# The second score product of an attention with the same 128-row stationary as the first

**Profiler page.** The page is one execution under the profiler, slowest core; times in us unless marked ns, Lnnn a source line. Parts: engine busy times, 40 slices in busy tenths (PEclk is TensorE's granted clock), DMA queues, the critical chain, the costliest instruction groups (busy, mean ns, idle before and its releaser), DMA issues.

```text
span 741.6 us, 10903 instructions
## 1 busy us (share of the span) xinstructions
PE 653.0 (88%) x3673; PEld 523.2 (71%) x3673; DVE 400.2 (54%) x997; ACT 254.0 (34%) x452; POOL 135.3 (18%) x206
## 2 busy tenths in 40 slices
PE   4979738899979999799999799997299889899996
PEld 3939627657765778558865699997047558699996
DVE  5969795843346343456556422223735728567663
ACT  1030104555436555454431023332010240355662
POOL 2040370200000000001010345552100102211110
PEclk9999969999999999899999599999599999899999
DMA  7400000220000600010043189991500000112201
GB/s 201 147 2 0 1 0 0 86 71 1 1 1 0 184 0 0 0 58 1 1 155 93 43 270 357 358 355 51 154 1 0 1 0 2 43 43 86 71 14 35
DMA packets 42055, 53.52 MB, mean 72 GB/s; under 512 B 6693, under 2 KB 32754, under 8 KB 41897
## 3 DMA queue, kind: packets, MB, share of 16 engines
q1 hardware_dynamic: 39362, 46.45, 19.9%
q0 software_dynamic: 2400, 6.56, 2.5%
q10 hardware_dynamic: 260, 0.09, 0.1%
HBM read 48.53 MB, written 4.56 MB: 72 GB/s over the span
## 4 chain that ended last, share of the span: by engine, by line
PE 76%; DVE 15%; ACT 3%; DMA 2%; issue 2%; POOL 0%; DVEq 0%; SPq 0%; ACTq 0%
PE ps L1463 9%; PE ps L1714 8%; PE ps L1318 8%; PE ps L1571 6%; PE ps L1580 6%; PE ps L1442 5%; PE ps L1452 5%; PE ps L1727 4%; PE ps L1441 4%; PE ps L1311 4%; PE ps L1422 4%; PE ps L1304 3%; PE ps L1622 3%; PE ps L1405 2%; DVE oh_src L748 1%
## 5 line engine op out<-in xcount | busy, mean ns | idle before, releaser
L917 DVE CUSTOM_DVE_ANT_0 big<-ps,logc 125x628 f32<-125x628 f32 x60 | 48.7, 812 | 92.4 <-PE ps L1442 92.4
L1318 PE MATMUL ps<-oh_src,oh_dst 125*125 125x314 bf16 x425 | 66.6, 323 | 25.5 <-DVE oh_dst L750 25.5
L1318 PEld LDWEIGHTS ps<-oh_src,oh_dst 125*125 125x125 bf16 x425 | 62.1, 150 | 29.6 <-DVE oh_dst L750 14.5
L575 ACT ACTIVATE big<-big,gneg 125x628 f32<-125x628 f32 x60 | 49.2, 819 | 92.6 <-POOL gneg L438 92.6
L1463 PE MATMUL ps<-vs,big 125*125 125x64 f32 x600 | 77.2, 276 | 0.0
L1463 PEld LDWEIGHTS ps<-vs,big 125*125 125x125 f32 x600 | 69.9, 188 | 7.8 <-ACT big L582 6.3
L613 ACT ACTIVATE big<-ps,b_moe 128x128 f32<-128x128 f32 x100 | 28.6, 368 | 77.6 <-PE ps L1571 77.6
L1082 DVE COPY big<-ps 128x256 f32<-128x256 f32 x25 | 10.6, 425 | 72.5 <-PE ps L1580 56.5
L1441 PE MATMUL ps<-parts 128*125 128x314 f32 x120 | 49.5, 412 | 0.0
L438 POOL TENSOR_TENSOR gneg<-gmax,minus_one 125x1 f32<-125x1 f32 x60 | 13.8, 229 | 194.2 <-DVE gmax L917 194.2
L1442 PE MATMUL ps<-parts 64*125 64x314 f32 x120 | 48.5, 404 | 0.0
(11 more groups left out here) (346 smaller groups left out, 1220.0 us busy)
## 6 DMA issues: line engine op xcount, KB each, us to landing
ring<-in_moe_w SPq DMA_DIRECT2D x18, 512.0 KB, 5.5
spare<-in_moe_w SPq DMA_DIRECT2D x16, 512.0 KB, 5.8
ring<-in_ffn_w SPq DMA_DIRECT2D x24, 256.0 KB, 3.2
gw<-in_moe_w SPq DMA_DIRECT2D x8, 512.0 KB, 5.5
gw<-in_gw SPq DMA_DIRECT2D x3, 1024.0 KB
rows<-in_rows SPq DMA_DIRECT2D x1, 2375.0 KB
logc<-in_moe_w SPq DMA_DIRECT2D x4, 512.0 KB
big<-in_moe_w SPq DMA_DIRECT2D x4, 512.0 KB
```

The costliest lines, as they stand in the source:

```text
L575: act.activation(probs[n % 3], probs[n % 3], ACT.Exp, bias=gneg[:, n:n + 1], accum_out=gden[:, n:n + 1]).then_inc(S("g_exp"), 1)
L917: dve.tensor_tensor_reduce(out=halves(probs[n % 3]), in0=pair(2 * (n % 2), TP), in1=halves(logc[:, n % NT, :]), scale=0.125, scalar=-3.0e3 ...
L1318: ins = mm(ps[0:TP, t, 0:HALF], oh_dst[:, u, t * TP:(t + 1) * TP], oh_src[:, u, 0:HALF], start=first, stop=last, skip_group_check=not (fir ...
```

**Old kernel.**

| | before |
|---|---|
| median of 3 runs | 739.9 us (736.81 to 742.07) |
| profiled execution | 743.66 us |
| its span | 741.6 us |
| PE busy | 653.0 us (88%) |
| PE weight loads busy | 523.2 us (71%) |
| DVE busy | 400.2 us (54%) |
| ACT busy | 254.0 us (34%) |
| POOL busy | 135.3 us (18%) |
| granted TensorE clock, mean | 0.942 |

**Reference program.**

```python
for i in range(L):                       # L = 3
    q = (x @ Wq[i] + bq[i]).reshape(N, H, Dh)   # N = 625, H = 4, Dh = 64
    k = (x @ Wk[i] + bk[i]).reshape(N, H, Dh)
    v = (x @ Wv[i] + bv[i]).reshape(N, H, Dh)
    score = jnp.einsum('ehd,ehd->eh', q[dst], k[src]) / np.sqrt(Dh)
    m = jax.ops.segment_max(score, dst, num_segments=N)
    ex = jnp.exp(score - m[dst])
    alpha = ex / jax.ops.segment_sum(ex, dst, num_segments=N)[dst]
    out = jax.ops.segment_sum(alpha[:, :, None] * v[src], dst, num_segments=N)
    x = out.reshape(N, H * Dh) + x @ Ws[i] + bs[i]
    ...
```

**Patch.** The second product takes the whole 128-row stationary of the first, so that q's low part meets k's low part too unless that is zero: the 64 rows of k's low part that face q's low part are filled with zeros. Each head gets a 128-row buffer for it; two of the four are new and share their place with a buffer of a later stage. GpSimd fills the zeros once, before the first layer, and TensorE waits for that ahead of the first layer's projection. VectorE writes k's low part to the same 64 rows as before, in the head's own buffer.

```diff
--- before.py
+++ after.py
@@ -140,14 +140,17 @@
         def T(name):
             return sb(name, [128, NC2, NP])
 
-        x_R, n_R, mix_R, h_R, y_R = [R(k) for k in ("x_R", "n_R", "mix_R", "h_R", "y_R")]
+        x_R, n_R, mix_R, h_R = [R(k) for k in ("x_R", "n_R", "mix_R", "h_R")]
+        with nc.sbuf_tensor("low_parts", [128, 2, NP], F32R) as low_parts:
+            pass
+        y_R = R("y_R")
 
 
 
         with nc.sbuf_tensor("parts", [128, 2 * GH + 2, NP], F32R) as parts:
             q_parts = [parts[:, h, :] for h in range(GH)]
             k_parts = [parts[:, GH + h, :] for h in range(GH)]
-            k_lo = [parts[:, 2 * GH + k, :] for k in range(2)]
+            k_lo = [parts[:, 2 * GH + k, :] for k in range(2)] + [low_parts[:, k, :] for k in range(2)]
 
 
         with nc.sbuf_tensor("spare0", [128, 4 * F0], F32) as spare0:
@@ -427,6 +430,12 @@
             pool.memset(ones[:], 1.0).then_inc(S("constants_ready"), 1)
             pool.wait_ge(S("counts_out"), 3)
             pool.memset(at_sb[:], 0.0).then_inc(S("constants_ready"), 1)
+            pool.wait_ge(S("constants_ready"), 6)
+            pool.wait_ge(S("count_floor"), 1)
+            for h in range(GH):
+                other = slice(64 - 64 * (h % 2), 128 - 64 * (h % 2))
+                pool.memset(k_lo[h][other].bitcast(F32), 0.0).then_inc(S("k_lo_padded"), 1)
+                pool.wait_ge(S("k_lo_padded"), h + 1)
 
 
             pool.wait_ge(S("bn_var"), 2)
@@ -880,7 +889,7 @@
                 for m in range(NC2):
                     for h, z in ((2 * m, slice(0, 64)), (2 * m + 1, slice(64, 128))):
                         dve.wait_ge(S("g_k"), i * 4 + h + 1)
-                        stt(out=halves(k_lo[m][z]), in0=pair(4 + 2 * m)[z], scalar=gcols[z, bass.ds(i * 8 + (2 + m), 1)],
+                        stt(out=halves(k_lo[h][z]), in0=pair(4 + 2 * m)[z], scalar=gcols[z, bass.ds(i * 8 + (2 + m), 1)],
                             in1=halves(k_parts[h][z]).bitcast(F32), op0=ALU.add, op1=ALU.subtract).then_inc(S("g_k_lo"), 1)
                 for t in range(3):
                     rows_in(i, t)
@@ -1433,13 +1442,12 @@
                         pe.wait_ge(S("g_rows_read"), i * NT + 2)
                     if n >= 2:
                         pe.wait_ge(S("g_max"), i * STEPS + n - 1)
-                    z = slice(64 * (h % 2), 64 * (h % 2) + 64)
                     rows_t = slice(t * TP, (t + 1) * TP)
                     for b in range(2):
                         cols_b = slice(b * HALF, (b + 1) * HALF)
                         dst = ps[0:TP, 2 * (n % 2) + b, 0:HALF]
                         mm(dst, q_parts[h][:, rows_t], k_parts[h][:, cols_b], start=True, stop=False)
-                        last = mm(dst, q_parts[h][z, rows_t], k_lo[h // 2][z, cols_b], start=False, stop=True)
+                        last = mm(dst, q_parts[h][:, rows_t], k_lo[h][:, cols_b], start=False, stop=True)
                     last.then_inc(S("g_scores"), 1)
 
                 def turn_probs(n):
@@ -1492,6 +1500,7 @@
                 turn_heads(1)
                 project(i + 1, False)
 
+            pe.wait_ge(S("k_lo_padded"), GH)
             project(0, True)
             with pe.Fori(0, GL - 1) as i:
                 attention(i, False)
```

**Effect.** Faster: a run takes 4.7% less time than it did.

| | before | after |
|---|---|---|
| median | 740.99 us (4 runs, 736.81 to 742.43) | 705.81 us (4 runs, 704.49 to 706.31) |
| span of the profiled execution | 741.6 us | 702.6 us |
| PE busy | 653.0 us (88%) | 610.7 us (87%) |
| PE weight loads busy | 523.2 us | 514.3 us |
| POOL busy | 135.3 us | 137.7 us |

The ratio is 0.9531, with a 95% interval from 0.9488 to 0.9574: the kernel became faster by 35.2 us. It has the same 3673 matmuls and 3673 weight loads; POOL has four instructions more, the fills with zeros.

What follows compares the result with a forecast made beforehand. TensorE was taken to bound the attention: hidden weight loads shorten the step from 2.98 to 2.24 us, 44 us over 60 steps, less 3 us or so given back by VectorE's work, giving 699 us, 8 times in 10 between 691 and 717 us.

Steps and rivals of the forecast that it cites:

- TensorE sets the pace of the attention: Attention: a steady 2.98 us step is 0.52 us turns, 1.32 us score products and 1.14 us weighing, without gaps.
- The exposed load belongs to a change of height: Score products: alternating 128 and 64 rows exposes about 0.19 us at each of four transitions; one height hides the loads.
- a rival, that loading a stationary again behind a product that uses the same one costs the time: Score products: reloading the same stationary costs the 0.19 us; transitions stay 0.33 us, time 740 us; within 1% had chance 0.09.
- The step: Attention: four score products fall from 1.32 to 0.58 us, the step from 2.98 to 2.24 us; 44 us over 60 steps.
- The other engines keep up: Attention: other engines just keep up, 2.2 us from last score product to exponential's end, with a step of slack.
- VectorE's other work: Attention: VectorE's head output every fifth step and other work in the last layer give back 3 us or so.
- The zeros cost nothing: Start: GpSimd writes the zeros while idle ahead of the first projection, so they should cost nothing.

**Why the prediction was right.**

The prediction was a time of 699 us in a range from 691 to 717 us; 705.81 us was measured. The main cause is that the kernel before changed the height of TensorE's stationary four times in a step (128, 64, 128, 64 rows, then 125 in the weighing), and each change set the next product back by about 0.19 us: its weight load no longer began behind the running product. With only the second product put back to 64 rows, and all the rest of the change kept, the kernel took 740.48 us, the time of before.

**TensorE sets the pace of the attention: right.** Three stretches of work, turns, scores and weighing, filled the step of 2.98 us without a gap, and shorter stretches of scores (by 0.67 us) and weighing (by 0.10 us) shortened the step one for one, to 2.21 us. As many products, loads and columns run in it, so no count gave this away, nor did the busy time of the weight loads, 523.2 us before and 514.3 us after. Their idle time does, with 20.4 us ahead of the loads of the second score product before and 1.4 us after, but the prediction did not use it. It saw the cost by setting the pace from start to start, 0.33 us, against that of a stage of the same kernel with the same columns and format, 0.145 us.

**The exposed load belongs to a change of height: right, and now shown.** The prediction took this from the comparison of two stages and named a rival, that loading a stationary again behind a product that uses the same one costs the time. The result answers that rival: the change loads one stationary four times in a row, and its products start 0.14 to 0.15 us apart behind the first. Half of the changes taken out by order alone, with both heights kept, gave a step of 2.60 us and 722.76 us. All stationaries 128 rows high but no two in a row the same gave 704.15 us. All four products 64 rows high, with q's low part left out, gave 0.14 to 0.15 us between starts inside the group, 2.60 us a step and 722.22 us. So neither the 64-row form nor the sameness of the stationary counts, only the change. It is the change between 64 rows and 125 or 128 that has the price: from the 128-row scores to the 125-row weighing the start takes 0.14 us after the change, and from the 125-row turns to the first score product 0.52 us pass with 128 rows and 0.69 us with 64. The moving operand has as many rows as its stationary, so no run tells the two apart, and none moves a 64-row stationary to the other half within a step. The Trainium skill, TensorEngine Tiling (Array Packing), section Key Properties, says that changing the tiling mode, and not merely the tile, drains TensorE. If 64 rows next to 125 or 128 are such a change, this case's traces agree, with 0.335 us from start to start at a change against 0.145 us without one. The runs show that price, not whether a drain, the load, or both make it up.

**The step: right.** 2.24 us was predicted for a step of 2.98 us, and 2.21 us measured. The four products take 0.65 us rather than 0.58, since the first start behind the turns is 0.22 us long, and the weighing, whose first load came behind a 64-row product too, gave 0.10 us more than was counted.

**The other engines keep up: nearly; a term that was put at nothing cost almost as much as the one that was named.** The prediction let VectorE's other work give back 3 us of 44. From the first to the last row maximum of a layer the three layers took 56.26, 56.27 and 56.32 us before and 43.02, 43.02 and 44.77 us after, 38.0 us less together. Over the 57 intervals between maxima, 0.77 us each would be 43.9 us, so 5.9 us were given back. They fall into two parts. In each layer the third and fourth intervals took 4.9 us before and 4.3 us after, so 0.9 us is given back there, 2.7 us in the three layers; the prediction had no term for it. There TensorE's turns now wait for ScalarE's copy of the turned probabilities (line 591), as the timeline at the start of the first layer after shows; these waits are 0.50 us of the 0.9, and what makes up the rest is not shown.

```profile
157.19 0.78 PE L1460 MATMUL ps<-ident,big 125*125 125x125 f32 x5 [0.30 <-ACT big L591]
...
159.79 0.78 PE L1460 MATMUL ps<-ident,big 125*125 125x125 f32 x5 [0.20 <-ACT big L591]
```

The other intervals give back 0.5 us in each of the first two layers and 2.2 us in the third, 3.1 us together, which is the size that the prediction gave to VectorE's work. In the third layer VectorE's additional work now fills its step and delays the next maximum, as its timeline after shows:

```profile
314.21 2.06 DVE L713 SCALAR_TENSOR_TENSOR mix_R<-mix_R,mv_ln,rows 125x256 f32<-125x256 f32 x5
316.19 0.81 DVE L926 CUSTOM_DVE_ANT_0 big<-ps,logc 125x628 f32<-125x628 f32 x1
...
321.21 2.06 DVE L725 SCALAR_TENSOR_TENSOR mix_R<-mix_R,rs_ln,rows 125x256 f32<-125x256 f32 x5
323.20 0.80 DVE L926 CUSTOM_DVE_ANT_0 big<-ps,logc 125x628 f32<-125x628 f32 x1
```

The maximum (line 926) starts right behind that work, with no idle time before it, and the negation that follows it comes 2.71 us after the one before, against 2.21 us in a steady step (timeline of GpSimd, same layer):

```profile
314.37 0.37 POOL L447 TENSOR_TENSOR gneg<-gmax,minus_one 125x1 f32<-125x1 f32 x1 [2.16 <-DVE gmax L926]
317.08 0.19 POOL L447 TENSOR_TENSOR gneg<-gmax,minus_one 125x1 f32<-125x1 f32 x1 [2.35 <-DVE gmax L926]
```

Before, all 60 maxima waited for TensorE; after, 39 do. That VectorE is what holds the others was read from the trace, and no run took that work away.

**The zeros cost nothing: right within what can be seen.** The fill ended at 137.23 us and TensorE's load for the first projection began at 137.30 us, behind 0.85 us of idle time, so the start of the attention seems to wait for the zeros, by less than a microsecond. With the fills and the wait kept and 64 rows put back, the ratio to the kernel before was 1.0023 (0.9993 to 1.0052).

The prediction's fall was 41 us. In the two traces the stretch from the first to the last maximum of the whole attention, the gaps between layers included, became 39.3 us shorter, the part ahead of it 1.7 us shorter and the part behind it 2.0 us longer, which is the 39.0 us between their spans. The medians lie closer, 35.2 us apart: the profiled execution before, with 743.66 us, was longer than all four timed ones, and that after, with 704.49 us, the shortest of its four. The parts around the attention, which the change hardly touches, move by some microseconds from execution to execution: what follows the last maximum took 362.2 us before, 364.2 us after, and 358.9 us in the kernel with the 64 rows put back, at mean granted clocks of 0.93, 0.93 and 0.95. How much of the last 4 us is that, no run tells.

**What to carry to other kernels.**

Read the pace of a chain of products from start to start, and compare it with that of a stage of the same columns and format; a difference of about one load points to a load that does not hide. No count and no busy time of the loads shows it, but the idle time ahead of them does. Where products with 64-row and 128-row stationaries alternate, give them one height by padding with zeros, or at least group them by height: here the padding was worth 35 us of 741 and the order alone 18 us. Once the engine that sets the pace gets faster, look at what an engine with slack does besides, and at the first steps of a layer: work that was free at 2.98 us a step is not all free at 2.21 us.

**What the runs showed of the hardware.**

- At a granted clock of 1.00, products of 314 columns in float32r start 0.14 to 0.15 us apart with 64 rows throughout as with 128 rows throughout, and loading the same stationary again costs the same as loading another (705.81 and 704.15 us). A change between 64 rows and 125 or 128 costs about 0.19 us each time; from 128 to 125 rows the start takes 0.14 us, with no such price.
- With 64 rows in all four products both borders had that price: the way in from the 125-row turns was 0.17 us longer (0.69 against 0.52 us), and the way out to the 125-row weighing about 0.19 us (0.23 against 0.14 us to the start of the weighing, and 1.14 against 1.04 us for it).
